# Attention's tensors packed into 88 KB a partition, first-half feed-forward released during blocks 2 and 3, transfers reordered

**Profiler page.** One profiled execution on the slowest core, in us unless ns is written; L12 is line 12 of the kernel. 1 busy time (PEld: TensorE's weight loads), 2 busy tenths in 40 slices (PEclk: granted clock), 3 DMA queues, 4 the chain that ended last, 5 costly groups with the idle time before them and its releaser, 6 DMA issues.

```text
span 2247.2 us, 27344 instructions; the slowest of 8 cores (2221.4 to 2247.2 us)
## 1 busy us (share of the span) xinstructions
PE 1926.0 (86%) x8586; PEld 793.2 (35%) x8586; DVE 826.5 (37%) x1453; ACT 958.7 (43%) x1377; POOL 415.8 (19%) x393
## 2 busy tenths in 40 slices
PE   0479988887788999999999988886979999699986
PEld 0133333322233444344444433321334444244432
DVE  1465456664441222222222467654512222122113
ACT  0145435653431277721377455545312677121101
POOL 2574352321010000000000333130100000000022
PEclk9999999988699999999999999975989999899999
DMA  9983331335399434444343413316696321642246
GB/s 180 221 236 125 99 104 52 72 113 107 105 176 183 77 71 121 122 86 77 53 119 94 115 34 99 99 43 141 152 195 101 93 84 46 176 78 39 66 131 234
DMA packets 159615, 253.70 MB, mean 113 GB/s; under 512 B 94146, under 2 KB 111058, under 8 KB 157812
## 3 DMA queue, kind: packets, MB, share of 16 engines
q1 hardware_dynamic: 144500, 178.55, 28.2%
q0 software_dynamic: 14976, 73.41, 19.5%
HBM read 239.31 MB, written 69.21 MB: 137 GB/s over the span
## 4 chain that ended last, share of the span: by engine, by line
PE 63%; DMA 15%; DVE 8%; ACT 5%; issue 5%; SPq 2%; POOL 2%; DVEq 0%; ACTq 0%; POOLq 0%
PE P L925 21%; PE P L940 12%; PE P L955 5%; PE P L969 5%; DMA w<-w 4%; PE P L871 3%; PE P L835 3%; PE P L900 2%; DMA xs<-x 2%; PE P L883 2%; DMA y_h<-yt 2%; PE P L912 2%; DMA hs<-y_h 2%; PE P L980 1%; ACT pT L1392 1%
## 5 line engine op out<-in xcount | busy, mean ns | idle before, releaser
L925 PE MATMUL P<-hA,w 128*128 128x512 bf16 x1376 | 305.5, 385 | 38.8 <-ACT gl L1438 20.8
L1450 ACT ACTIVATE mT<-P,negc 128x1024 bf16<-128x1024 f32 (+1 forms) x320 | 299.6, 984 | 64.1 <-PE P L955 62.2
L925 PE MATMUL P<-hB,w 128*128 128x512 bf16 x1376 | 305.0, 384 | 17.5 <-DMA w<-w 9.4
L1438 ACT ACTIVATE gl<-P,cols 128x512 bf16<-128x512 f32 (+1 forms) x176 | 120.9, 687 | 466.5 <-PE P L925 455.2
L940 PE MATMUL P<-w,mida 128*128 128x512 bf16 x1024 | 245.2, 379 | 0.8 <-DVE midb L1215 0.8
L1215 DVE SCALAR_TENSOR_TENSOR mida<-P,cols,gl 128x512 bf16<-128x512 f32 x128 | 95.9, 750 | 362.6 <-ACT gl L1438 362.2
L925 PEld LDWEIGHTS P<-hA,w 128*128 128x128 bf16 x1376 | 135.5, 99 | 208.0 <-issue 51.9
L1392 ACT ACTIVATE pT<-P,lgt 128x1024 bf16<-128x1024 f32 (+1 forms) x224 | 170.6, 790 | 81.8 <-PE P L900 42.4
L925 PEld LDWEIGHTS P<-hB,w 128*128 128x128 bf16 x1376 | 135.3, 99 | 186.1 <-issue 29.5
L1580 POOL DMA_DIRECT2D w<-w x88 | 46.8, 534 | 811.6 <-PE P L925 766.4
L955 PE MATMUL P<-qh,kh 96*128 96x512 bf16 (+3 forms) x640 | 161.6, 348 | 5.8 <-ACT mT L1450 3.7
(11 more groups left out here) (150 smaller groups left out, 2229.6 us busy)
## 6 DMA issues: line engine op xcount, KB each, us to landing
w<-w POOLq DMA_DIRECT2D x88, 512.0 KB, 6.0
yt<-y_h SPq DMA_DIRECT2D x32, 512.0 KB, 4.4
y_h<-yt SPq DMA_DIRECT2D x32, 512.0 KB, 2.8
yw<-y_h SPq DMA_DIRECT2D x24, 512.0 KB, 4.0
y_h<-yw SPq DMA_DIRECT2D x24, 512.0 KB, 3.0
w<-w POOLq DMA_DIRECT2D x4, 2816.0 KB, 37.2
xs<-x SPq DMA_DIRECT2D x16, 512.0 KB, 6.6
y_h<-yf SPq DMA_DIRECT2D x16, 512.0 KB, 4.9
```

Of the source, the lines that this page charges most:

```text
L925: i_ = e.matmul(bank((kind, l, hh, m, sp)), FF[l]["w1"][:, n * 2048 + c * 256 + o:n * 2048 + c * 256 + o + 128], hcol(HT[1 - l], c, hh * 1 ...
L1438: e.activation(out=FF[l]["gl"][0:rows[1] - rows[0], n * 512:n * 512 + 512], in_=bank(tile, rows=rows), func=AF.Gelu, bias=lcol(l, "b1g", m ...
L1450: e.activation(out=FF[l]["mT"][:, n * 1024 + lo:n * 1024 + hi], in_=bank(("ms", h, qb, j), hi - lo, lo), func=AF.Exp, bias=negc[:, h:h + 1 ...
```

**Timings so far.**

| | before |
|---|---|
| median of 3 runs (range) | 2245.47 us (2244.44 to 2248.74) |
| profiled execution, own time | 2248.72 us |
| its span, slowest core (all cores) | 2247.2 us (2221.4 to 2247.2) |
| granted TensorE clock, by core | 0.937 to 0.946 |
| TensorE busy | 1926.0 us, 86% |
| ScalarE, VectorE, GpSimd busy | 958.7, 826.5, 415.8 us |
| DMA moved | 253.70 MB, mean 113 GB/s |
| chain that ended last: TensorE, DMA, VectorE, ScalarE | 63%, 15%, 8%, 5% |

**Computes.**

```python
def reference(x, ...):                       # x: (8, 2048, 1024), one batch entry a core
    xn = layernorm(x)
    s = latent_attention(xn)                 # 16 heads of 64+32, causal, then W_o
    y = xn
    for l in range(2):                       # two layers
        q, k, v = split(shift_token(y) @ wqkv[l])          # 8 heads of 64
        q, k = rotary_xpos(l2norm(q) * qs, l2norm(k) * ks)
        y = y + local_attention(q, k, v) @ wo[l]           # window of 512, looks one window back
        h = layernorm(shift_token(y)) * ln_g + ln_b
        a, g = split(h @ w1[l] + b1[l])                    # 2 x 2730 columns
        y = y + (a * gelu(g)) @ w2[l] + b2[l]
    return x + s * silu(y)
```

**Change tried.**

1. Attention's tensors are packed into two neighbouring regions, so that `midb` no longer shares SBUF with them: `sqb` holds four slots in place of eight, `hs` goes (the shifted half is reloaded into `yt`), `t1` goes (the product is written into `qf`/`kf` directly), `nl` lies in unused rows of `selt`. The norm sum `ns` is made in two groups of four.
2. `hold` for a first half is now the end of block 3's projections, and so is the wait of its first GELUs.
3. `w1` has 5 buffers in place of 6 (the sixth's room goes to `gl`). `w2` is loaded in 10 pieces, each behind a chunk, in place of 2, and each part of the product waits for its own pieces.
4. The normalised x is no longer stored to HBM (`xf`, `sty0`) and read back; x is read again and normalised on GpSimd (`yx`).
5. Layer 0's `wqkv` load waits for the transpose of tile 9; the rope table loads after tile 3's; the bias rows are split once, at the start; the eight loads of the latent output wait for single chunks of the last half.
6. The model's costs and ranks are new, DMA takes a shared wire, so the order on every engine can differ.

```diff
-            hold = [("pv", l, 3, 7, 3), ("de", l, 3, 3)]
+            hold = [("v", l, 3, 3, 1), ("qk", l, 3, 7, 1)]
...
-    for name, size in [("const", 3392), ("A", 33024), ("B", 33024), ("W1", 24576), ("W2", 45056), ("MX", 12288),
-                       ("ML", 40960), ("GE", 3072), ("YR", 12288), ("YB", 4096)]:
+    for name, size in [("const", 3584), ("A", 33024), ("B", 33024), ("W1", 24576), ("MX", 12288), ("W2", 45056),
+                       ("ML", 44032), ("YR", 12288), ("YB", 4096)]:
...
         if kind == "ns":
-            l, b = key
-            L.wait_ge("sq", l, b, 7)
+            l, b, g = key
+            for ch in CHS[4 * g:4 * g + 4]:
+                L.wait_ge("sq", l, b, ch)
...
             if hh == 0 and m < 2:
-                L.wait_ge("rt2", l, 3, 7)
-                L.wait_ge("t1", l, 3, 7)
+                L.wait_ge("v", l, 3, 3)
+                L.wait_ge("qk", l, 3, 7)
...
-        elif kind == "xf":
+        elif kind == "yx":
             t, = key
+            y = AT[0]["yt"][:, (t % 3) * 1024:(t % 3) * 1024 + 1024]
+            L.wait_ge("ldy", 0, t)
+            e.tensor_scalar(out=y, in0=y, scalar1=mv0[:, 2 * t:2 * t + 1], scalar2=rsd0[:, t:t + 1], op0=ALU.subtract,
+                            op1=ALU.mult).then_inc(*L.sig("yx", t))
...
             l, = key
             if l:
                 L.wait_ge("aa", 0, 1, 21, 1)
-                L.wait_ge("gg", 0, 1, 20, 1)
+                L.wait_ge("md", 0, 1, 21, 1)
+            else:
+                L.wait_ge("tr0", 9)
             e.dma_start(out=AT[l]["wqkv"][:, :], in_=w_qkv[l]).then_inc(*L.dma("D_wqkv", "ldqkv", l))
...
         elif kind == "ldw2":
-            l, i = key
+            l, n = key
             room_of_feed_forward(L, l)
-            e.dma_start(out=FF[l]["w2"][:, i * 11264:(i + 1) * 11264], in_=w_2[l, :, i * 11264:(i + 1) * 11264]
-                        ).then_inc(*L.dma("D_w2", "ldw2", l, i))
+            if n:
+                L.wait_ge("aa", l, 0, 2 * n, 1)
+            m0, m1 = W2_LOADS[n]
+            part = n // 2
+            e.dma_start(out=FF[l]["w2"][:, m0 * 1024:m1 * 1024], in_=w_2[l, :, m0 * 1024:m1 * 1024]
+                        ).then_inc(*L.dma(f"D_w2_{part}", "w2in", l, part))
         elif kind == "ldw1":
             l, hh, m = key
-            n = ((l * 2 + hh) * NM + m) % 6
+            n = ((l * 2 + hh) * NM + m) % 5
...
-        elif kind == "sty0":
-            t, = key
-            L.wait_ge("xf", t)
-            e.dma_start(out=y0_h[t * 128:t * 128 + 128, :], in_=yf[:, (t % 2) * 1024:(t % 2) * 1024 + 1024]
-                        ).then_inc(*L.dma(f"D_y0{t % 2}", "sty0", t))
...
             L.wait_ge("mp", 15, 3, LAST_J[3])
-            e.dma_start(out=oA[:, c * T:(c + 1) * T], in_=o_h[c * 128:c * 128 + 128, :]).then_inc(*L.dma("D_oA", "ldo", c))
+            L.wait_ge("aa", 1, 1, 2 * c + 3, 1)
+            e.dma_start(out=oA[:, c * T:(c + 1) * T], in_=o_h[c * 128:c * 128 + 128, :]).then_inc(*L.dma("D_oA", "oin"))
```

More of the change, by code:

```diff
@@ L137, in ready @@
                     return None
-                t = max(t, o.done + (0.0 if o.eng == s.eng and not o.lag else 0.12))
+                t = max(t, o.done + (0.0 if o.eng == s.eng and not (o.lag or o.mb) else 0.12))
             for ev in s.behind:
@@ L194, in schedule @@
             s.done = now[e] + s.lag
+            if s.mb:
+                begin, other = max(wire[e], now[e]), wire["sp" if e == "pool" else "pool"]
+                shared = max(0.0, min(other - begin, s.mb * 2 / MB_US))
+                wire[e] = begin + shared + (s.mb - shared * MB_US / 2) / MB_US
+                s.done += 2.2 + wire[e] - now[e]
             self.order[e].append(s)
@@ L620, in emit @@
     ko, ks, fsq = rm.put("ko", 2048, BF16), rm.put("ks", 3072, BF16), rm.put("fsq", 24 * 512, BF16)
-    vs, rope = rm.put("vs", 2 * 1536, BF16), rm.put("rope", 2 * T, BF16)
+    vs = rm.put("vs", 2 * 1536, BF16)
+    bhi, blo = rm.put("bhi", 1024, BF16, 2), rm.put("blo", 1024, BF16, 2)
     ones, srow = rm.put("ones128", 128, BF16), rm.put("srow_sb", 256, F32)
+    rm = Room(at["MX"], at["W2"])
+    rope, brow = rm.put("rope", 2 * T, BF16), rm.put("brow", 1024, F32, 2)
     rm = Room(at["YR"], at["YB"])
@@ L630, in emit @@
         a = {}
-        for name, n, dt in [("wo", 4096, BF16), ("sqb", 4096, BF16), ("qf", 4096, BF16), ("kf", 6144, BF16),
+        for name, n, dt in [("wo", 4096, BF16), ("sqb", 2048, BF16), ("qf", 4096, BF16), ("kf", 6144, BF16),
                             ("oN", 4096, BF16), ("vf", 9216, BF16), ("selt", 1024, BF16), ("rn", 1024, BF16),
-                            ("pT", 3072, BF16), ("rec", 1024, F32), ("hs", 1024, F32), ("rr", 2048, BF16),
-                            ("t1", 1024, BF16), ("t2", 1024, BF16), ("nl", 512, F32), ("tab", 4096, BF16)]:
+                            ("pT", 3072, BF16), ("rec", 1024, F32), ("rr", 2048, BF16), ("t2", 1024, BF16),
+                            ("tab", 4096, BF16)]:
+            if name == "selt":
+                a["nl"] = nc.alloc_sbuf_tensor_at(f"nl{l}", [48, 512], F32, offset=rm.lo)
             a[name] = rm.put(f"{name}{l}", n, dt)
@@ L679, in emit @@
     sems = {}
-    for s in ("pe", "act", "dve", "pool", "D_const", "D_w2", "D_b2", "D_br", "D_tab0", "D_tab1", "D_wo", "D_wqkv", "D_wO", "D_oA",
+    for s in ("pe", "act", "dve", "pool", "D_const", "D_rope", "D_b2", "D_b2s", "D_br", "D_tab0", "D_tab1", "D_wo", "D_wqkv", "D_wO", "D_oA",
               "D_sl", "D_zr"):
@@ L847, in tensor_step @@
         elif kind == "ns":
-            l, b = key
-            L.wait_ge("sq", l, b, 7)
-            L.take(("ns", l, b))
-            for ch in range(8):
-                i_ = e.matmul(bank(("ns", l, b))[0:16, :], sel[:, ch * 16:ch * 16 + 16], AT[l]["sqb"][:, ch * 512:ch * 512 + 512],
-                              start=ch == 0, stop=ch == 7)
-            i_.then_inc(*L.sig("ns", l, b))
+            l, b, g = key
+            for ch in CHS[4 * g:4 * g + 4]:
+                L.wait_ge("sq", l, b, ch)
+            L.take(("ns", l, b, g))
+            for i, ch in enumerate(CHS[4 * g:4 * g + 4]):
+                i_ = e.matmul(bank(("ns", l, b, g))[0:16, :], sel[:, ch * 16:ch * 16 + 16], AT[l]["sqb"][:, i * 512:i * 512 + 512],
+                              start=i == 0, stop=i == 3)
+            i_.then_inc(*L.sig("ns", l, b, g))
         elif kind == "bc":
@@ L975, in tensor_step @@
             L.wait_ge("ldwO")
-            for c in range(8):
-                L.wait_ge("ldo", c)
+            L.wait_ge("oin")
             L.take(("fo", t, hf))
@@ L1148, in vector_step @@
             L.wait_ge("wo", l, t, hf)
-            L.wait_ge("ldy", l, t)
+            if l == 0:
+                L.wait_ge("yx", t)
+            else:
+                L.wait_ge("ldy", l, t)
             y = AT[l]["yt"][:, (t % 3) * 1024 + hf * 512:(t % 3) * 1024 + hf * 512 + 512]
@@ L1168, in vector_step @@
                 L.wait_ge("tr1", l, t - 2)
-            for hf in range(2):
-                src = AT[l]["yt"][:, (t % 3) * 1024:(t % 3) * 1024 + 512] if hf == 0 else AT[l]["hs"][:, (t % 2) * 512:(t % 2) * 512 + 512]
-                o = (t % 2) * 1024 + hf * 512
-                if t < 2 and l == 0:
-                    L.wait_ge("tr0", 14 + t)
-                if t < 2 and l == 1:
-                    L.wait_ge("tr2", 14 + t)
-                i_ = e.tensor_scalar(out=AT[l]["nb"][:, o:o + 512], in0=src, scalar1=mv[:, 2 * t:2 * t + 1],
-                                     scalar2=rsd[:, t:t + 1], op0=ALU.subtract, op1=ALU.mult)
-            i_.then_inc(*L.sig("nb", l, t))
+            if t < 2:
+                L.wait_ge("tr0" if l == 0 else "tr2", 14 + t)
+            e.tensor_scalar(out=AT[l]["nb"][:, (t % 2) * 1024:(t % 2) * 1024 + 1024],
+                            in0=AT[l]["yt"][:, (t % 3) * 1024:(t % 3) * 1024 + 1024], scalar1=mv[:, 2 * t:2 * t + 1],
+                            scalar2=rsd[:, t:t + 1], op0=ALU.subtract, op1=ALU.mult).then_inc(*L.sig("nb", l, t))
         elif kind == "gbh":
@@ L1209, in vector_step @@
                 L.wait_ge("w2", l, 7, 1)
-            if m >= 16:
-                room_of_feed_forward(L, l)
-                L.wait_ge("ldb2", l)
+            if m >= 16 and l == 0 and hh == 0:
+                room_of_attention(L, 0)
             if m == 21:
@@ L1361, in scalar_step @@
         elif kind == "nr":
-            l, b = key
-            L.wait_ge("ns", l, b)
-            if b >= 2:
-                L.wait_ge("bc", l, b - 2, 7)
-            nl = AT[l]["nl"]
-            e.activation(out=nl[0:16, :], in_=bank(("ns", l, b), rows=(0, 16)), func=AF.Ln, bias=eps[0:16, 2:3], scale=1.0
-                         ).then_inc(*L.sig("nl", l, b))
-            L.wait_ge("nl", l, b)
-            e.activation(out=AT[l]["rn"][0:16, (b % 2) * 512:(b % 2) * 512 + 512], in_=nl[0:16, :], func=AF.Exp, bias=0.0,
-                         scale=-0.5).then_inc(*L.sig("nr", l, b))
+            l, b, g = key
```

(30 more changed lines are left out.)

239 lines of the change are left out of this document (111 added, 128 removed).

**After the run.** Run time went down by 3.3%.

The changed kernel takes 2173.57 us (2168.18 to 2175.79) against 2246.3 us of the kernel before on the same chip. The ratio is 0.9668, with a 95% interval of 0.9643 to 0.9692: about 73 us won.

A forecast was written before the change was run, and what follows sets the result against it. TensorE was taken to set the time wherever it has its data, so its waits and low-clock stretches could be won: 28 + 60 + 20 + 15 = 123 us, less 15 for table loads, net 108, giving 2137 us, 8 in 10 within 2090 to 2185.

The forecast's parts named there:

- The end of attention: End of attention, layers 0 and 1: feed-forward chunks fill TensorE's idle and low-clock time from block 3's projections on, 60 us won.
- The waits for weights: TensorE's 22.2 us of waits for w1 and w2 should mostly go with w2 in pieces, 20 us won.
- The front: Start of kernel: less DMA traffic brings the first product from 84.8 us to 55 to 60 us, 28 us won.
- Reading x again: Layer 0's attention: reading x again and normalising it on GpSimd costs nothing on the path.
- The last half: Stretch at 1920 us and its neighbour: loading the latent output earlier wins about 15 us.
- Table loads: ScalarE, GELU and Exp interleaved: perhaps 30 more loads each side of a switch, 38 to 77 us, 15 lost on path.
- The way to end slower: Fixed order makes TensorE wait for ScalarE at nearly every switch, 60 us lost per layer, about 2275 us; slower 0.07.

**Why the prediction was right in its direction, and which of its steps failed.**

The forecast was 2137 us within 2090 to 2185; the kernel took 2173.57 us against 2246.3 before, ratio 0.9668 (0.9643 to 0.9692). The sum of the parts was 108 us, the gain 73 us. That the time still lies in the range is partly luck: the largest term of the forecast, 60 us by the early release of feed-forward chunks, gave nothing, and about 21 us came from parts for which nothing was forecast. Points of time below are medians over the eight cores of one profiled execution of each kernel; by them the last product of the changed kernel comes 79.5 us earlier.

**Main cause.** No part makes most of the gain. The largest is that w2 is loaded in ten pieces between the chunks' loads, in place of two loads of 5.8 MB that stand before the next `w1` in the same DMA queue. With the two large loads back and all else kept, the kernel took 2198.18 us (ratio 0.9774), the last product came 31.4 us later, and TensorE waited 43.5 us for weights against 10.9. The last half of the changed kernel is 21.4 us shorter, and the packing with the moved rope and bias work is worth 21.2 us. The gain can also be followed step by step. With everything put back except the packing and the moved work, and the instruction order made by the old costs and ranks, the last product lies at 2198.7 us, 21.2 us earlier than in the kernel before. With w2 in pieces and the early release added to that, it lies at 2152.9, another 45.8 us. The front and last transfers with the new order give the last 12.5 (2140.4). What the release is worth in the old order, or with two large loads, wasn't measured by itself.

**The end of attention: 60 us forecast from the release, none measured. This is the step that failed.** The prediction counted the idle time and the low clock of TensorE at the end of block 3 as won, because feed-forward chunks could run there. They do run there: the first is at 541.9 us against 596.5, and the granted clock from 560 to 600 us is 0.83 to 1.00 in place of 0.50 to 0.59. But with the release alone undone the kernel took 2159.24 us (ratio 0.9631), no more than the changed one. On one core, busy time times clock, an estimate of the work done, was 36.4 against 33.6 us from 540 to 600 us, but 128.1 against 132.6 from 600 to 740 us. The chunks delay attention, whose last score in layer 0 is at 590.3 us with the release and 572.2 without. The loads of w2 need the room of attention's tensors, so they start at 660.2 us in place of 637.0, six of the ten within 4 us, and the DMA engines are busy at a share of 1.01 to 1.05 from 660 to 740 us. TensorE waits 10.9 us for weights, and 2.8 us without the release. The prediction took the idle stretch as if nothing but TensorE bounded the way to the next barrier. Some of it was won in another way: with the release undone, the time from the last value projection to the last output product is 61.5 and 57.1 us in the two layers, against 71.5 and 69.7 before.

**The waits for weights: 20 us forecast, 9 measured as waits.** The prediction read 22.2 us as waits for w1 and w2; both stand at products of w1. They fell to 12.0 us on the slowest core, and from 20.2 to 10.9 us by the median. The mechanism is right, and the pieces are worth more than that, 31.4 us, because the rest of the change makes the wait behind two large loads longer: it is 43.5 us with two loads and all else changed. The early release isn't the main reason, since with everything put back, the release too, it is 38.0 us. What remains changed there are the packing, the moved rope and bias work and five `w1` buffers in place of six; none of them was tested alone.

**The front: 28 us forecast, 22.0 at the first score, of which 9 by the transfers and the order. This step was too large.** The first product came where it was forecast, at 55.2 us (55 to 60), 28.6 us earlier, but that lead isn't kept. With the wqkv load held back, it falls on the tiles of block 2, where a tile of x came 21.5 us late and TensorE waited 19.3 us. Without the hold on wqkv the first product was 18.7 us later and the first projection of layer 0 4.9 us earlier, at 2168.39 us (ratio 0.9678). At the first score of layer 0 the lead is 22.0 us. Of these, 13.3 are there with everything put back; with the y0 store, wqkv and the last loads put back, the first score was 6.7 us later, and with the old order besides 9.0. Reading x again "costs nothing on the path" was wrong: with the store back, the first score came 4.8 us later, but the stretch from there to w2 was 10.6 us shorter, and the kernel took 2160.38 us (ratio 0.9642).

**The last half: 15 us forecast, 21.4 measured.** The hole was a SiLU on ScalarE waiting 18.2 us for its load of y, ahead of a GELU that TensorE needed. The prediction expected the latent output to be loaded earlier; it is loaded later. In the kernel before, its eight loads are issued in a row at 1913.4 us, ahead of the load of y at 1937.9; in the changed kernel the load of y is issued at 1861.4 us and the first of the eight at 1881.5. With their new waits alone undone, the stretch from layer 1's first w2 product to the last stage was 6.6 us longer (332.6 against 326.0 us), with the y0 store and wqkv put back besides only 1.9, with the old order alone 1.4. With all of these undone it was 18.9 us longer (344.9), and TensorE stood 20.4 us behind the SiLU: either the waits or the new order are enough to avoid most of the hole.

**Table loads: 15 us lost on the path forecast, not separated.** There are 49 in place of 27, 28 us of ScalarE's time, below the 38 to 77 forecast: 24 of them stand before GELU, 11 more than before, where about 30 more were expected. With the release undone there are 25, so they may be among the reasons why attention ends later with it (last score 590.3 against 572.2 us), but no run took them away alone. The Trainium skill, page "ScalarE: Activation LUTs", section "What ACT_TABLE_LOAD costs", gives about 1283 ns a load and about 1380 ns more of drain for every switch to a different set. The trace agrees with the first, 1283 ns, and doesn't show the second: where a SiLU of the kernel before lies between two GELUs, the loads stand 0.01 to 0.02 us from the activations beside them.

**The packing: nothing forecast, about 21 us measured** for it with the moved rope and bias work, as what is left when all else is put back (ratio 0.9905, 0.9869 to 0.9941).

**The way to end slower**, TensorE waiting for ScalarE at nearly every switch of tables, didn't come. Its waits behind GELU were 12.7 us in the changed kernel. Before they were 23.3, of which 18.3 are the one at the start of the last half; so the others rose from 5.0 to 12.7 us, far from the 120 us of that way.

**What to carry to other kernels.**

When a wait before a stage is lifted, ask what the early work delays and what the stage needs next: here early chunks delayed attention, and with it the moment at which the next weights had room to load. Loads that are each held behind a step don't spread out if all of them also wait for one late event. Large loads whose data is needed late belong in pieces between the small ones that are needed soon. A part whose removal costs nothing may still be covered by another, so undo parts together before calling them worthless, and look at points of time over all cores rather than at the total.

**What the runs showed that was not expected.**

- The DMA engines were busy all the time and moved little. In the kernel with everything put back but the packing and the moved work, one core of eight stood from 40 to 100 us and started its first product at 129.8 us; the median of the cores was 77.9. Its stretches, in the columns above:

```profile
40.00:60.00 20.00, 0.00 (x0) 0.00 (x0) 0.00 (x0) 0.00 (x0) 0.00 (x0) 1.00 1.40 61
60.00:80.00 20.00, 0.00 (x0) 0.00 (x0) 0.00 (x0) 0.00 (x0) 0.00 (x0) 1.00 1.42 18
80.00:100.00 20.00, 0.00 (x0) 0.00 (x0) 0.00 (x0) 0.00 (x0) 0.00 (x0) 1.00 1.02 29
```

The share is 1.40 and more at 61 and 18 GB/s. In the profiled executions of all kernels no other core moved under 120 GB/s in either of these two stretches, though single cores reached a share of 1.29 to 1.33 at 123 to 132 GB/s. What held that core is open.
- While the weights of a first half loaded, the DMA share was 1.01 to 1.03 at 166 to 192 GB/s from 680 to 740 us of the changed kernel. These rates count a weight as it is written, in bf16, and it is read from HBM in float32: over the whole execution the profile gives 245.31 MB moved, but 239.32 MB read from HBM and 60.83 MB written. Nearly all of the traffic from 700 to 740 us is in the weights' queue, 165.1 and 173.5 GB/s, so the 166 and 173 GB/s moved are, as an estimate, 332 and 346 GB/s read. The Trainium skill, page "DMA: Bandwidth & Descriptors", section "Bandwidth", gives each core about 358 GB/s when both cores of an HBM domain stream; the estimate lies just below it, so the loads had little room left there.
- A higher mean clock did not mean a shorter time: 0.958 to 0.965 by core in the profiled run of the changed kernel, 0.948 to 0.954 in that with the release undone, which took no longer.
